# First mixing, routing and expert stage of a graph network kernel: work moved between engines, and loads awaited in parts

### Which function is being tuned?

```python
def _L0_gnn_ref(x, edge_index, W, a_src, a_dst, bias):
    ...
    alpha = exp_a / jnp.maximum(seg_sum[dst], 1e-10)
    msgs = h_src * alpha[:, :, None]
    agg = jax.ops.segment_sum(msgs, dst, num_segments=N)
    return agg.reshape(N, H * F) + bias

def _L0_ffn_ref(x, Wr, br, W1, b1, W2, b2, gamma, beta):
    ...
    logits = jnp.mean(x, axis=1) @ Wr + br
    routing_weights = jax.nn.softmax(logits, axis=-1)
    ...
    top_w, top_i = jax.lax.top_k(rw_tok, K)          # K = 2 of 8
    top_w = jax.nn.softmax(top_w, axis=-1)
    h = jax.nn.gelu(jnp.einsum('nd,edf->enf', xf, W1) + b1[:, None, :], approximate=False)
    y = jnp.einsum('enf,efd->end', h, W2) + b2[:, None, :]
    ...
    out = _layer_norm(out + x, gamma, beta)

x = x + _L0_gnn_ref(_layernorm(x), edge_index, ...)
x = x + _L0_ffn_ref(_layernorm(x)[None], ...)[0]
x = x + _L1_gnn_ref(...)
x = x + _L1_ffn_ref(...)
```

### Which lines change?

The bias is loaded in the edge layer and added to `x` there, one round of windows after every fourth batch from the sixth on. In `mix_first` VectorE merges the accumulators, ScalarE applies the normalization (scale and shift), tiles are double and VectorE goes on to the next round meanwhile; the sum over the nodes is gathered by TensorE in PSUM from the normalized windows. The router's weights are loaded in `mix_first`. `route_first` asks only for the first matrix and first bias of each expert and does not wait for them; `feed_first` asks for the rest, waits for each part where it is first used, and scales the second matrices. The last round of `feed_first` is finished window by window. The diff, cut to its core:

```diff
-def edges_first(nc, k, ctx, accs):
+def edges_first(nc, k, a, ctx, accs):
...
+            if m == R:
+                sp.dma_start(bias[:, :], a["L0_gnn_bias"].partition_broadcast(P)).then_inc(bias_in, 16)
...
+        def add_bias(r):
+            at = slice(r * UNR, (r + 1) * UNR)
+            v.wait_ge(bias_in, all_bias_in)
+            c.inc(v.tensor_tensor(k.x[:, at, :], k.x[:, at, :], bias[:, :].unsqueeze(1).to_broadcast([P, UNR, D]),
+                                  ALU.add))
...
+            if m >= 5 and m % 4 == 1 and m // 4 <= WROUNDS:
+                add_bias(m // 4 - 1)
...
-        bias = sb("bias0", [P, D])
-        inv = sb("inv0", [P, UNR, H0])
-        xn = sb("xn1", [P, UNR, D])
-        norm = Norm(ctx, nc, k, "ln1")
-        ps_t = [ctx.enter_context(nc.psum_tensor(f"ps1_t{i}", [P, BANK], F32)) for i in range(2)]
-        loaded, all_loaded = k.loads_in, k.expect_loads(1)
+        two = range(2)
+        inv = [sb(f"inv0_{b}", [P, UNR, H0]) for b in two]
+        xn = [sb(f"xn1_{b}", [P, UNR, D]) for b in two]
+        stats = [sb(f"ln1_stats{b}", [P, UNR, 6]) for b in two]
+        std = [sb(f"ln1_std{b}", [P, UNR]) for b in two]
+        shift = [sb(f"ln1_shift{b}", [P, UNR]) for b in two]
+        TB = 4
+        ps_t = [ctx.enter_context(nc.psum_tensor(f"ps1_t{i}", [P, BANK], F32)) for i in range(TB)]
+        ps_n = [ctx.enter_context(nc.psum_tensor(f"ps1_n{c}", [P, BANK], F32))[:, 0:1] for c in range(DC)]
+        ln = k.ln_rounds
+        k.ln_rounds += WROUNDS
+        shifted = []
...
+            sp.dma_start(k.wr[:, :, :], a["L0_ffn_Wr"].rearrange("(c p) e -> p c e", p=P)).then_inc(k.loads_in, 16)
+            sp.dma_start(k.br[:, :], a["L0_ffn_br"].unsqueeze(0)).then_inc(k.loads_in, 16)
 
         @block.vector
         def _(v):
             c = k.chain_on(v)
-            v.wait_ge(loaded, all_loaded)
-
-            def trip(i):
-                c.enter(i, Norm.LINKS + 6, WROUNDS - 1, first=1)
-                at = bass.ds(i * UNR, UNR)
-                vals = k.acc0[:, at, 0:D].rearrange("p w (h f) -> p w h f", h=H0)
-                wait(v, merged, i + 1)
-                c.link(v.tensor_scalar(inv[:, :, :], k.acc0[:, at, D:R0], 1e-10, None, ALU.max))
-                c.inc(v.tensor_tensor(k.x[:, at, :], k.x[:, at, :],
-                                      bias[:, :].unsqueeze(1).to_broadcast([P, UNR, D]), ALU.add))
-                c.link(v.reciprocal(inv[:, :, :], inv[:, :, :]))
-                c.link(v.tensor_tensor(vals, vals, inv[:, :, :].unsqueeze(3).to_broadcast([P, UNR, H0, F0]), ALU.mult))
-                c.link(v.tensor_tensor(k.x[:, at, :], k.x[:, at, :], k.acc0[:, at, 0:D], ALU.add))
-                norm.on_vector(v, c, i, lambda j: k.x[:, i * UNR + j, :])
-                v.tensor_copy(k.rstd[:, at], norm.rstd[:, :])
-                c.inc(v.tensor_copy(k.mean[:, at], norm.mv[:, :, 0]))
-                wait(v, turned, i * UNR)
+
+            def scale_of(r):
+                at = slice(r * UNR, (r + 1) * UNR)
+                v.wait_ge(k.ln_std, ln + r + 1)
+                c.inc(v.reciprocal(k.rstd[:, at], std[r % 2][:, :]))
+
+            def shift_of(r):
+                at = slice(r * UNR, (r + 1) * UNR)
+                c.inc(v.scalar_tensor_tensor(out=shift[r % 2][:, :], in0=k.mv1[:, at, 0], scalar=-1.0,
+                                             in1=k.rstd[:, at], op0=ALU.mult, op1=ALU.mult))
+                shifted.append(c.count)
+
+            for r in range(WROUNDS):
+                b, at = r % 2, slice(r * UNR, (r + 1) * UNR)
+                vals = k.acc0[:, at, 0:D]
+                by_head = vals.rearrange("p w (h f) -> p w h f", h=H0)
+                c.inc(v.tensor_tensor(inv[b][:, :, :], k.acc0[:, at, D:R0], k.acc0_odd[:, at, D:R0], ALU.add))
+                summed = c.count
+                c.inc(v.tensor_tensor(vals, vals, k.acc0_odd[:, at, 0:D], ALU.add))
+                v.wait_ge(k.dve_steps, summed)
+                c.inc(v.tensor_scalar(inv[b][:, :, :], inv[b][:, :, :], 1e-10, None, ALU.max))
+                bounded = c.count
+                if r:
+                    scale_of(r - 1)
+                v.wait_ge(k.dve_steps, bounded)
+                c.inc(v.reciprocal(inv[b][:, :, :], inv[b][:, :, :]))
+                c.wait()
+                if r:
+                    shift_of(r - 1)
+                c.link(v.tensor_tensor(by_head, by_head, inv[b][:, :, :].unsqueeze(3).to_broadcast([P, UNR, H0, F0]),
+                                       ALU.mult))
+                c.link(v.tensor_tensor(k.x[:, at, :], k.x[:, at, :], vals, ALU.add))
                 for j in range(UNR):
-                    norm.apply(v, xn[:, j, :], k.x[:, i * UNR + j, :], j).then_inc(normed, 1)
-                c.leave()
-
-            rounds(v, WROUNDS, trip)
-            v.wait_ge(xt_ready, WIN)
-
-            v.tensor_reduce(k.total[:, :], k.xt[:, :, 0:N], AX_X, ALU.add)
+                    c.inc(v.bn_stats(stats[b][:, j, :], k.x[:, r * UNR + j, :]))
+                c.wait()
+                for j in range(UNR):
+                    ins = v.bn_aggr(k.mv1[:, r * UNR + j, :], stats[b][:, j, :])
+                    if j < UNR - 1:
+                        c.inc(ins)
+                ins.then_inc(k.ln_var, 1)
+            scale_of(WROUNDS - 1)
+            c.wait()
+            shift_of(WROUNDS - 1)
+            v.wait_ge(turned, WIN)
+            for dc in range(DC):
+                c.inc(v.tensor_copy(k.total[:, dc:dc + 1], ps_n[dc]))
 
         @block.scalar
         def _(act):
-
-            def trip(i):
-                norm.on_scalar(act, i, k.eps)
+            def apply(r, j):
+                w = r * UNR + j
+                act.activation(xn[r % 2][:, j, :], k.x[:, w, :], ACT.Identity, scale=k.rstd[:, w:w + 1],
+                               bias=shift[r % 2][:, j:j + 1]).then_inc(normed, 1)
+
+            def take(r, j):
+                w = r * UNR + j
+                act.wait_ge(turned, w + 1)
+                act.copy(k.xt[:, :, w * P:(w + 1) * P], ps_t[w % TB][:, 0:D].rearrange("p (c n) -> p c n", c=DC)
+                         ).then_inc(xt_ready, 1)
+
+            for r in range(WROUNDS):
+                act.wait_ge(k.ln_var, ln + r + 1)
+                act.activation(std[r % 2][:, :], k.mv1[:, r * UNR:(r + 1) * UNR, 1], ACT.Sqrt, bias=k.eps[:, 0:1]
+                               ).then_inc(k.ln_std, 1)
+                act.wait_ge(k.dve_steps, shifted[r])
+                wait(act, turned, (r - 1) * UNR)
                 for j in range(UNR):
-                    wait(act, turned, i * UNR + (j + 1))
-                    act.copy(k.xt[:, :, bass.ds((i * UNR + j) * P, P)],
-                             ps_t[j % 2][:, 0:D].rearrange("p (c n) -> p c n", c=DC)).then_inc(xt_ready, 1)
-
-            rounds(act, WROUNDS, trip)
+                    apply(r, j)
+                    if j > 1:
+                        take(r, j - 2)
+                take(r, UNR - 2)
+                take(r, UNR - 1)
...
+            for w in range(WIN):
+                rows = LAST if w == WIN - 1 else P
+                of = xn[w // UNR % 2][:, w % UNR, :]
+                pe.wait_ge(normed, w + 1)
+                for dc in range(DC):
+                    pe.matmul(ps_n[dc], of[0:rows, dc * P:(dc + 1) * P], k.ones[0:rows, 0:1], start=(w == 0),
+                              stop=(w == WIN - 1))
+                wait(pe, xt_ready, w - TB + 1)
+                for dc in range(DC):
+                    mm = pe.transpose(ps_t[w % TB][:, dc * P:(dc + 1) * P], of[:, dc * P:(dc + 1) * P], k.ident[:, :])
+                mm.then_inc(turned, 1)
...
+            c.inc(v.tensor_copy(k.tws[:, :], ps[:, 16:16 + TOP]))
+            c.link(v.tensor_copy(k.tw_col[:, :], ps[0:TOP, 32:32 + P]))
...
-            v.wait_ge(w_in, 16 * 4 * TOP)
-            for e in range(TOP):
-                v.tensor_scalar(k.w2[:, e, :, :], k.w2[:, e, :, :], tws[:, e:e + 1], None, ALU.mult)
-            v.wait_ge(pe_done, 3)
-            v.tensor_copy(k.b2row[:, :], ps_b[:, 0:D])
...
+                x = sp.value_load(k.idx[0:1, e:e + 1], min_val=0, max_val=E0 - 1)
                 one_of = bass.ds(x, 1)
                 sp.dma_start(k.w1[:, e, :, :], a["L0_ffn_W1"][one_of, :, :].rearrange("o (c p) f -> p (o c) f", p=P)
-                             ).then_inc(w_in, 16)
-                sp.dma_start(k.w2[:, e, :, :], a["L0_ffn_W2"][one_of, :, :].rearrange("o (c p) f -> p (o c) f", p=P)
-                             ).then_inc(w_in, 16)
+                             ).then_inc(k.up_in[e], 16)
                 sp.dma_start(k.b1[:, e, :], a["L0_ffn_b1"][one_of, :].rearrange("o (c p) -> p (o c)", p=P),
-                             allow_slow_non_contiguous=True).then_inc(w_in, 16)
-                sp.dma_start(b2[e:e + 1, :], a["L0_ffn_b2"][one_of, :]).then_inc(w_in, 16)
-            sp.wait_ge(w_in, 16 * 4 * TOP)
...
+            for e in range(TOP):
```

(121 more changed lines are left out.)

### Where does the old version spend its time?

The page is one execution under the profiler, slowest core; times in us unless marked ns, Lnnn a source line. Parts: engine busy times, 40 slices in busy tenths (PEclk is TensorE's granted clock), DMA queues, the critical chain, the costliest instruction groups (busy, mean ns, idle before and its releaser), DMA issues. The chain is left out here.

```text
span 2015.6 us, 29940 instructions
## 1 busy us (share of the span) xinstructions
PE 1381.4 (69%) x6938; PEld 955.9 (47%) x6938; DVE 1477.4 (73%) x3722; ACT 1100.7 (55%) x4270; POOL 1079.6 (54%) x1124
## 2 busy tenths in 40 slices
PE   5346576676576319997866787788878777665086
PEld 4234444444354217775444555555555554354064
DVE  5568787887787863445869999999999998776143
ACT  2256666766666313322441888888888888232033
POOL 1377777777774300000527777777777775100555
PEclk9667777777777559998987988988888888866599
DMA  5744444444442019000458767766667664225465
GB/s 126 192 127 131 132 124 125 137 123 136 129 123 58 3 42 325 2 0 6 146 194 252 204 196 204 205 201 200 197 199 205 195 195 142 61 66 118 164 190 141
DMA packets 141115, 287.87 MB, mean 143 GB/s; under 512 B 25507, under 2 KB 66977, under 8 KB 140821
## 3 DMA queue, kind: packets, MB, share of 16 engines
q0 software_dynamic: 58192, 175.85, 30.2%
q1 hardware_dynamic: 82758, 110.13, 18.6%
HBM read 241.17 MB, written 48.86 MB: 144 GB/s over the span
## 5 line engine op out<-in xcount | busy, mean ns | idle before, releaser
L769 POOL DMA_INDIRECT e_rows<-h_rows,src_col x416 | 429.6, 1033 | 127.0 <-issue 124.5
L1214 POOL DMA_INDIRECT e_rows<-kv_rows,src_col x320 | 307.7, 962 | 99.7 <-issue 58.9
L930 ACT ACTIVATE e_rows<-e_rows 128x32 f32<-128x32 f32 x1664 | 357.7, 305 | 0.8
L999 PE MATMUL e_sum<-e_rows,e_of_dst 128*128 128x264 f32 x832 | 293.5, 506 | 77.8 <-DVE e_rows L866 71.1
L1469 ACT ACTIVATE e_rows<-e_rows 128x64 f32<-128x64 f32 x1168 | 292.7, 335 | 0.3
L1547 PE MATMUL e_query<-q,e_to_dst 128*128 x1248 | 215.5, 309 | 90.4 <-DVE e_rows L1282 68.0
L999 PEld LDWEIGHTS e_sum<-e_rows,e_of_dst 128*128 128x128 f32 x832 | 196.0, 251 | 128.8 <-DVE e_rows L866 78.3
L1588 PE MATMUL e_sum<-e_rows,e_of_dst 128*128 128x260 f32 x640 | 205.5, 447 | 3.9 <-DVE acc L1370 3.4
L1547 PEld LDWEIGHTS e_query<-q,e_to_dst 128*128 128x128 bf16 x1248 | 124.7, 104 | 146.2 <-issue 104.8
L1370 DVE TENSOR_TENSOR acc<-acc,e_sum 128x260 f32 x299 | 125.8, 421 | 54.8 <-PE e_sum L1588 20.7
L1588 PEld LDWEIGHTS e_sum<-e_rows,e_of_dst 128*128 128x128 f32 x640 | 122.8, 216 | 31.7 <-DVE acc L1370 13.8
(11 more groups left out here) (402 smaller groups left out, 2911.8 us busy)
## 6 DMA issues: line engine op xcount, KB each, us to landing
sorted_rows<-zeros SPq DMA_DIRECT2D x1, 14560.0 KB
rows<-sorted_rows SPq DMA_DIRECT2D x56, 260.0 KB, 2.9
e_rel<-step_rel SPq DMA_DIRECT2D x26, 512.0 KB, 4.1
e_to_dst<-step_rel SPq DMA_DIRECT2D x52, 256.0 KB, 4.1
e_rows<-h_rows,src_col POOLq DMA_INDIRECT x416, 2.9
e_to_typ<-step_typ SPq DMA_DIRECT2D x52, 128.0 KB
e_rows<-kv_rows,src_col POOLq DMA_INDIRECT x320, 3.8
kv_rows<-kv SPq DMA_DIRECT2D x5, 768.0 KB, 3.5
```

The lines of the kernel that those rows point to most:

```text
L769: pool.indirect_dma_start(out=g[t // BATCH % R][:, t % BATCH, :], out_offset=None, in_=k.h_rows[:, :], in_offset=bass.IndirectOffsetOnAxis ...
L930: ins = act.activation(x, x, ACT.Copy, scale=row[:, D + h:D + h + 1])
L999: pe.matmul(psm[t % NB], of_dst[q][:, s % GROUP, :], g[m % R][:, s, :], start=True, stop=True).then_inc(summed, 1)
L1214: pool.indirect_dma_start(out=rows_at(t, 1)[:, 0, :], out_offset=None, in_=k.kv_rows[:, :], in_offset=bass.IndirectOffsetOnAxis(ap=k.src_c ...
```

### How long did it take before?

| what | value |
|---|---|
| time, median of 3 runs | 2019.4 us (2018.72 to 2021.09) |
| profiled execution, own time | 2017.31 us |
| profiled execution, span | 2015.6 us |
| PE busy | 1381.4 us (69%) |
| DVE busy | 1477.4 us (73%) |
| ACT busy | 1100.7 us (55%) |
| POOL busy | 1079.6 us (54%) |
| mean granted TensorE clock | 0.808 |

### What happened to the run time?

Change in run time: -1.6%.

The changed kernel takes 1990.18 us (median of 4 runs, 1986.1 to 1993.11) where the kernel before takes 2019.62 (median of 4, 2018.72 to 2021.09): ratio 0.9839, 95% interval 0.9817 to 0.9861. It is 1.4% to 1.8% faster, inside the forecast range and 4 us above the forecast itself. The profiled execution took 1986.1 us with a span of 1984.4, so the spans differ by 31.2 us.

The account below looks back on a forecast made before the run. The prediction took the stages as a strict sequence, with VectorE bounding mixing: -24 mixing, -6 routing, -4 last feed round, +1 edge layer, sum -33, so 2019.4 becomes 1986 us, range 1979 to 1995.

Parts of the forecast that it names:

- GpSimd's merge collides with VectorE: First mixing round: its 20.6 us are slowed by GpSimd's additions, which run beside VectorE in 18.20 of them.
- Rounds of 7.6 us, bounded by VectorE: Mixing: about 7.6 us a round, 38 for five, without contention; TensorE's two more products, 6 a round, leave VectorE bounding.
- A tail of 8 us and a routing step of 1.5: End of mixing: last windows some 8 us and routing's first step 1.5, where wait, reduction and router load took 11.7.
- mixing term: Mixing, to the routing's first step: 72.6 us becomes 48.5, so -24.
- The node sum on TensorE: Mixing: two more TensorE products a window, estimated 1.2 us a window and 6 a round, with VectorE still bounding.
- Routing, where only the first matrices are awaited: Routing: TensorE, which started at 758.0 after waiting for all eight loads, starts about 6 us sooner.
- Last round: Last feed round: VectorE's 9.6 us alone after the last product become some 5.5 by windows, so -4.
- Bias additions in the edge layer: Edge layer: five additions of at most 1.7 us go where VectorE idles; cost 1 us in all, through delayed GpSimd.
- The strongest way to slower: Every gather pushed back, mixing bound by TensorE-ScalarE ping-pong at over twice 6 us a round, late second matrix: about 2025 us.
- The late second matrix: Experts: one condition of the about 2025 us case; otherwise the second matrices were to come during the 19.6 us up phase.

### Why was the prediction right, and where its terms were off?

The main cause of the gain is the first mixing: from its start to the first routing step it went from 72.25 to 50.69 us, 21.6 of the 31.2 us by which the spans differ. A kernel with the mixing part of the change alone, and everything behind it as before, had the same 50.69 us and was 19.0 us faster than the kernel before on its chip (ratio 0.9913, 0.9891 to 0.9935). The prediction said -24 for this, -6 for the routing, -4 for the last expert round and +1 for the edge layer, -33 in all and 1986 us. The medians are 2019.62 and 1990.18 us, so 29.4 less. The total came nearer than its terms: mixing gave 2.4 us less than forecast and the edge layer cost 1.4 more, the last round gave 0.9 more, and the part of the kernel behind the change, for which there was no term, was 1.2 us shorter. That part of the agreement is luck.

Within mixing, VectorE's busy time falls by 23.0 us (59.95 to 36.95). Its rows give 22.7 of it: the five normalizations of 1.70 us that went to ScalarE (8.5), the reduction over the nodes (6.7), and 7.5 by which its three large operations of the first round are shorter, while the merge takes the place of the bias addition. Put back one by one, the merge on GpSimd costs the stage 7.8 us, the bias additions cost it 6.7, and the node sum on VectorE gains 1.3. The normalization was not put back by itself, and these figures need not add up, as the parts share one loop.

**GpSimd's merge collides with VectorE: right.** The first round took 20.3 us before, and the other four 10 each; in the changed kernel the first took 7.3. In the 20.3 GpSimd worked beside VectorE less than the forecast had it: for the first 3.1 us VectorE only waited. With the merge put back on GpSimd in the otherwise changed kernel, mixing took 58.5 us instead of 50.7: VectorE waited 3.0 us for the first merged round (GpSimd from 671.02, VectorE from 674.02), and its additions and products of two tensors in SBUF took 3.69 and 4.13 us instead of 1.49. The Trainium skill, "SBUF — State Buffer", section "Who interferes with whom", says that a `tensor_tensor` with both inputs in SBUF contends with GpSimd's reads, and its section "SBUF: two separate sides" that the pair of ports is an exclusive lock for the whole instruction. The trace agrees: statistics with one input stayed at 1.73 us beside GpSimd, and an operation on five elements a partition with two tensor inputs took 2.78 us there and ended at 688.43, as GpSimd's last addition did (688.41). That fits a lock better than a shared rate.

**Rounds of 7.6 us, bounded by VectorE: the failed step.** VectorE's own round is 7.4 us, as in rounds 1 and 2 of the changed kernel. Rounds 3 to 5 took 8.23. TensorE's window was well sized (1.17 us, forecast 1.2, so 5.9 a round), and from 6 being less than 7.6 the prediction concluded that VectorE bounds. But the engines form a loop: the square root of one round stands on ScalarE behind the copies of the last two windows of the round before, which wait for TensorE. Throughput compared engine by engine does not see this. With the root moved ahead of those two copies, and nothing else, all rounds took 7.4 us and mixing 47.4. The five rounds together took 39.5 us where 38 were forecast.

**A tail of 8 us and a routing step of 1.5: 9.5 forecast, 11.2 measured.** The tail is the last windows after VectorE's last statistics. The same order cost 2.39 us of waiting for the last root. Rounds and tail together are 3.2 us more than the 38 and 9.5 forecast. The forecast's own sum hid part of it: 38, 8 and 1.5 make 47.5, and it wrote 48.5, so that with the right sum its mixing term was -25. As written (-24 against -21.6) the term was 2.4 us too large.

**The node sum on TensorE: its products were put at no cost, since VectorE was to bound; they had one.** The 6.66 us reduction is gone, but its replacement, two products a window, nearly doubles TensorE's time there, and through the loop it stretches three rounds and the tail. With the reduction back on VectorE mixing took 49.4 us, 1.3 less. In the order that the change has, this part did not help. With the root moved ahead it does: 47.4 us with the sum on TensorE against 49.4 on VectorE, where the root already followed the variances by 0.03 us.

**Routing, where only the first matrices are awaited: -6 forecast, -7.0 measured.** TensorE began 5.1 us after the experts were known instead of 12.4. Of this 1.1 us came back inside the up phase, mostly since the bias-row product now stands in its middle; the second matrices, landed 2.6 us before that product, held nothing up. Net -5.9.

**Last round: -4 forecast, -4.9 measured,** 18.93 us instead of 23.83, by finishing window by window.

**Bias additions in the edge layer: +1 forecast, +2.4 measured between the two profiled executions.** The mechanism was right, its size was not: VectorE has room there, but GpSimd bounds that stage with gathers that follow each other after 0.30 us, and the gather beside an addition took 1.58 us (three times) or 1.09 (twice) instead of 0.95, 2.2 us for five additions. The five traces with the additions there began mixing 0.8 to 2.6 us later than before, and with them taken out again it began at 668.3 us (668.8 before). Put into mixing instead, they made that stage 6.7 us longer, and the routing began 3.9 us later, so the move paid for itself. They stood there between the square root and the shift that ScalarE's normalization waits for, so in the same loop; another place was not tried.

The strongest way to slower that was named, a ping-pong of TensorE and ScalarE at over 12 us a round, existed in kind but not in size: the loop took 8.23 us. The late second matrix, its other condition, did not come about.

What stays open: the medians differ by 29.4 us and the profiled spans by 31.2. The changed kernel's four runs spread over 7 us, and the one profiled was the fastest; which stage varies between them was not traced. Where the same code was traced twice, mixing took 50.69 us both times, while the part behind the change took 1062.9 to 1071.1 us in the six traces of the changed kernel and its variants.

### What carries over to other kernels?

When work moves from the bounding engine to two others, compare loops and not only the load of each engine: follow one round's result through every engine's queue until it releases the next round, and put the instruction that another engine waits for ahead of copies that no engine is waiting for (50.7 to 47.4 us here). A part that seems to earn nothing may do so only in the order it was tried in, as the node sum on TensorE did. An elementwise pass on GpSimd beside VectorE operations with two SBUF inputs can be worse than the same pass on VectorE (58.5 against 50.7 us here). An engine with room is not a free place for work if the engine that bounds the stage is slowed beside it.

### What did the runs show of the hardware that was not expected?

In mixing the granted clock stayed at 0.50, the 1.2 GHz level, from the second round on (678.47 to 721.82), with TensorE at work on transposes and one-column products in 6.24 us of an 8.24 us round (694.10 to 702.34). In the first expert round, on products of 320 columns, it was 0.91, and over the last round 0.98. The Trainium skill, "TensorE: Matmul & The Clock Gate", section "What's actually happening", says that the throttled state is the default and that activity releases it. The expert round agrees; in mixing the engine was active and the clock was not released, and a kernel has to take its durations there from rows at the low level: 1.17 us a window.

The sum's products are not cheap for being one column wide: two blocks of 128 by 128 take 0.85 us of products and 0.98 us of weight loads in a window, where its two transposes take 0.67 and 0.48.
